# Routing logits from a folded gate matrix, with the up projection in f16 halves and U's matmuls behind the routing table

**Profiler page.** How to read it: one execution, slowest core, us unless ns; L and a number is a source line. 1 busy time by engine, 2 the same in 40 slices (tenths; PEclk the granted TensorE clock), 3 DMA queues, 4 the chain that set the end, 5 groups by cost and what they waited for, 6 DMA issues and landing times.

```text
span 420.7 us, 10739 instructions
## 1 busy us (share of the span) xinstructions
PE 334.4 (79%) x3231; PEld 258.5 (61%) x3232; DVE 274.4 (65%) x635; ACT 240.1 (57%) x516; POOL 144.2 (34%) x183
## 2 busy tenths in 40 slices
PE   4999972189999999989999999926988761866473
PEld 4367761188887998879887999923554320523353
DVE  2331169636776677656776666652676899779977
ACT  3246541336664576546664555543786998697262
POOL 2034624524545555454545555230000000451100
PEclk9995557579999999999999999985899997789588
DMA  7972158544562234522232222225000000012206
GB/s 216 416 239 84 51 221 259 109 140 132 148 151 50 55 97 102 136 56 51 40 51 49 41 43 47 38 25 199 2 2 0 0 0 1 2 51 75 76 0 199
DMA packets 29672, 38.44 MB, mean 91 GB/s; under 512 B 7958, under 2 KB 24918, under 8 KB 29398
## 3 DMA queue, kind: packets, MB, share of 16 engines
q1 hardware_dynamic: 21782, 26.94, 19.0%
q0 software_dynamic: 7872, 11.28, 14.4%
HBM read 24.25 MB, written 11.87 MB: 86 GB/s over the span
## 4 chain that ended last, share of the span: by engine, by line
PE 50%; DVE 21%; issue 12%; DMA 7%; ACT 5%; SPq 2%; POOLq 1%; DVEq 1%; POOL 0%; ACTq 0%
PE ps L1473 16%; PE ps L1457 13%; DVE peak L1237 3%; PE ps L1345 3%; DVE early L1256 3%; DMA x_rows<-early,row_of_result 3%; DMA early<-h_rows,row_now 3%; PE ps L1507 2%; PE ps L1354 2%; PE ps L1360 2%; PE ps L1337 2%; DVE early L1227 2%; PE ps L1540 2%; DVE early L1138 2%; DVE wdec L1227 1%
## 5 line engine op out<-in xcount | busy, mean ns | idle before, releaser
L778 ACT ACTIVATE early<-ps,b_now 128x128 f32<-128x128 f32 x256 | 79.9, 363 | 76.0 <-PE ps L1457 67.5
L1457 PE MATMUL ps<-early,w_area 128*128 128x128 f16 x1536 | 93.5, 222 | 5.7 <-issue 4.3
L1457 PEld LDWEIGHTS ps<-early,w_area 128*128 128x128 f16 x1536 | 89.2, 99 | 10.6 <-issue 8.3
L1473 PE MATMUL ps<-w_area,early 128*128 128x256 f16 x768 | 91.1, 273 | 1.2 <-DVE early L1140 0.6
L1473 PEld LDWEIGHTS ps<-w_area,early 128*128 128x128 f16 x768 | 71.7, 98 | 13.7 <-DVE early L1140 4.6
L623 POOL DMA_INDIRECT x_rows<-early,row_of_result x32 | 52.0, 1626 | 57.9 <-DVE early L1149 42.8
L1140 DVE TENSOR_TENSOR early<-early 128x256 f16<-128x256 f32 x128 | 54.5, 426 | 4.4
L1138 DVE CAST early<-early 128x256 f16<-128x256 f32 x128 | 40.3, 315 | 24.1 <-ACT early L778 23.6
L1540 PE MATMUL ps<-h_tok,w1qT 128*128 128x512 f16 x128 | 32.2, 403 | 19.9 <-DVE early L1229 13.7
L600 POOL DMA_INDIRECT early<-h_rows,row_now x32 | 32.4, 1011 | 24.8 <-POOL row_now L597 24.8
L1149 DVE SCALAR_TENSOR_TENSOR early<-ps,weight_now,peak 128x256 f32<-128x256 f32 x32 | 15.5, 484 | 35.8 <-PE ps L1473 35.8
(11 more groups left out here) (227 smaller groups left out, 522.2 us busy)
## 6 DMA issues: line engine op xcount, KB each, us to landing
w_area<-in_L_ffn_W_dram SPq DMA_DIRECT2D x8, 1024.0 KB, 5.4
wdec<-in_L_cond_W_dec_dram SPq DMA_DIRECT2D x1, 3855.0 KB, 17.2
x_sb<-in_x_dram SPq DMA_DIRECT2D x4, 512.0 KB, 4.9
h_rows<-h_cut SPq DMA_DIRECT2D x4, 512.0 KB, 3.0
x_rows<-x_sb SPq DMA_DIRECT2D x1, 2048.0 KB, 10.1
wdec<-in_L_ffn_w_dram SPq DMA_DIRECT2D x2, 1024.0 KB, 8.2
x_sb<-x_rows SPq DMA_DIRECT2D x8, 256.0 KB, 5.2
h_cut<-early POOLq DMA_DIRECT2D x8, 256.0 KB, 2.3
```

Of the source, the lines that this page charges most:

```text
L778: ins = act.activation(g32[v][:, f * P:(f + 1) * P], hidden(f), ACT.Gelu, bias=b1_now[:, u, f:f + 1], scale=1.0 / W_SCALE)
L1457: ins = pe.matmul(dst, w[u][:, c * F + f * P:c * F + (f + 1) * P], xgT[v][:, (part_x * DC + c) * P:(part_x * DC + c + 1) * P], start=(m == ...
L1473: ins = pe.matmul(ps[:, 4 + v, 0:D], g[v][:, f * P:(f + 1) * P], w[u][:, WN + f * D:WN + (f + 1) * D], start=(f == 0 and m == 0), stop=(f ...
```

**Timings so far.**

| what | value |
|---|---|
| median of 3 | 422.47 us |
| profiled execution, its span | 422.41 us, 420.7 us |
| PE, DVE, ACT, POOL busy | 79%, 65%, 57%, 34% |
| up, turn and logits loop (22.5 to 55 us), granted clock 31 to 55 us | 0.50 |
| L584 POOL low half of one tile of h, mean | 672 ns, x16 |
| L607 POOL four accumulating transfers | 68.69 to 77.59 us |
| BitNet weights, two loads of 1 MB, issue to landing (median) | 8.2 us |
| rows of x out, 2 MB, issue to landing | 10.1 us |

**Task.**

```python
dg, db, ug, ub = cond @ down_gamma, cond @ down_beta, cond @ up_gamma, cond @ up_beta
act = relu(x @ (down_project * dg + db))             # 64 columns
h = act @ (up_project * ug + ub) + x
logits = h @ Wg                                      # 8 experts
idx1, idx2 = the two largest logits; w1, w2 = their softmax shares, normalised
pos1 = (cumsum(mask1) - mask1)[idx1]; pos2 = (cumsum(mask2) - mask2 + sum(mask1))[idx2]
keep = pos < C                                       # C = 1024 slots of an expert
ye = gelu(xe @ W1 + b1) @ W2 + b2                    # on the rows of h sorted by expert
x = x + ye[idx1, pos1] * w1 * keep1 + ye[idx2, pos2] * w2 * keep2
U = (cond @ W_dec + b_dec).reshape(B, 257, 30)       # second layer
y = x @ (U[:256] @ V) + U[256] @ V
x = x + bit_linear(silu(conv(bit_linear(y, w1))), w2)
```

**Modification.** Wg is added to the down projection as 8 more columns, so act_x holds 64 rows of relu(down) and 8 rows of x @ Wg. A gate matrix of 72 x 8 (w_up @ Wg above an identity) then gives logits of a tile in one matmul. The up projection takes three f16 products of halves, two tiles to a PSUM bank. Running counts come from one scan and two matmuls, and one-hots are made per tile and choice by tensor_scalar. U's matmuls stand behind the slot table on TensorE. GpSimd's four accumulating transfers and their store come early, the rows of x go out after the last rows of h, and the absolute sums of the BitNet weights stand inside ScalarE's expert loop. The exponentials' normalisation is regrouped.

```diff
+            sp.wait_ge(tokens_in[0], 16)
+            sp.dma_start(h_rows[T:T + P, D:ROW], x_sb[:, 0, 0:2 * E]).then_inc(shares_out, 16)
+            sp.dma_start(x2_rows[T:T + 4 * P, :].rearrange("(p i) d -> p i d", p=P), x_sb[:, 0:4, :]).then_inc(x_rows_out, 16)
...
+            def save_h(n):
+                sp.wait_ge(h_low_cut, TPB // 2 * (n + 1))
                 sp.dma_start(h_by_tile[:, n * TPB:(n + 1) * TPB, 0:D],
                              h_cut[:, n * TPB:(n + 1) * TPB, :].bitcast(F32)).then_inc(h_rows_out, 16)
-                if n == 0:
-                    sp.dma_start(h_rows[T:T + P, 0:D], h_cut[:, 0, :].bitcast(F32)).then_inc(h_rows_out, 16)
-            sp.dma_start(x2_rows[T:T + 4 * P, :].rearrange("(p i) d -> p i d", p=P), x_sb[:, 0:4, :]).then_inc(x_rows_out, 16)
-            sp.dma_start(x2_by_tile, x_sb[:, :, :]).then_inc(x_rows_out, 16)
-            sp.dma_start(h_rows[T:T + P, D:ROW], x_sb[:, 0, 0:2 * E]).then_inc(shares_out, 16)
+
+            save_h(0)
+            sp.dma_start(h_rows[T:T + P, 0:D], h_cut[:, 0, :].bitcast(F32)).then_inc(h_rows_out, 16)
+            for n in range(1, NBLK - 1):
+                save_h(n)
             sp.wait_ge(shares_made, 2)
             sp.dma_start(h_by_tile[:, :, D:ROW], shares.rearrange("p i s e -> p i (s e)")).then_inc(shares_out, 16)
+            save_h(NBLK - 1)
+            sp.wait_ge(tokens_in[1], 16)
+            sp.wait_ge(tokens_in[2], 16)
+            sp.wait_ge(tokens_in[3], 16)
+            sp.dma_start(x2_by_tile, x_sb[:, :, :]).then_inc(x_rows_out, 16)
             sp.wait_ge(u_summed, 4)
             sp.wait_ge(u_bias_summed, 1)
...
+            pool.wait_ge(constants_made, 10)
+            pool.wait_ge(x_rows_out, 16)
+            for k in range(4):
+                pool.indirect_dma_start(out=x2_rows, out_offset=bass.IndirectOffsetOnAxis(ap=spare_rows[:, k:k + 1].bitcast(U32), axis=0),
+                                        in_=x_sb[:, k, :], in_offset=None, compute_op=ALU.add).then_inc(result_added[k % 2], 16)
+
+            for n in range(NBLK):
+                blk = slice(n * BLK, (n + 1) * BLK)
+                pool.wait_ge(relu_done, n + 1)
+                pool.wait_ge(act_high_cut, n + 1)
+                pool.tensor_tensor(act_lo[:, blk], act_x[0:H, blk], act_hi[:, blk], ALU.subtract).then_inc(act_low_cut, 1)
+
+            def cut_first_lo(step):
+                pool.wait_ge(w_scaled, step + 1)
+                part_of = slice(step * CK, (step + 1) * CK)
+                pool.tensor_tensor(w_lo[0][:, part_of], raw[0][:, part_of], w_hi[0][:, part_of], ALU.subtract).then_inc(w_low_cut, 1)
+
+            cut_first_lo(0)
+            cut_first_lo(1)
+            for j in range(PAIRS):
+                two = slice(2 * j, 2 * j + 2)
+                pool.wait_ge(h_high_cut, j + 1)
+                pool.tensor_tensor(h_cut[:, two, D:2 * D], h_tok[:, two, :], h_cut[:, two, 0:D], ALU.subtract).then_inc(h_low_cut, 1)
+                if j == 1:
+                    cut_first_lo(2)
+            cut_first_lo(3)
...
-            pool.wait_ge(hT_done, NT)
+            pool.wait_ge(up_summed, PAIRS)
             gather(0, 0, 0)
...
+                act.activation(act_x[0:H, blk], ps[0:H, 4, :], ACT.Relu).then_inc(relu_done, 1)
+                act.activation(act_hi[:, blk], ps[0:H, 4, :], ACT.Relu).then_inc(act_high_cut, 1)
+
+            def cut_h(j):
+                act.wait_ge(h_done, j + 1)
+                act.activation(h_cut[:, 2 * j:2 * j + 2, 0:D], h_tok[:, 2 * j:2 * j + 2, :], ACT.Copy).then_inc(h_high_cut, 1)
...
+            cut_first(0)
+            cut_first(1)
             act.wait_ge(logits_shifted, 2)
             act.activation(expd[:, :, :], shifted[:, :, :], ACT.Exp).then_inc(exp_done, 1)
             act.activation(exp2nd[:, :], gap[:, :], ACT.Exp).then_inc(exp_done, 1)
             act.activation(gelu_once[:, :], gelu_once[:, :], ACT.Gelu)
+            cut_h(0)
+            cut_first(2)
+            act.wait_ge(b1_turned, 1)
+            act.activation(b1T[:, :], ps[:, 7, 64:64 + E * FC], ACT.Copy).then_inc(b1_turned, 1)
+            cut_h(1)
+            cut_first(3)
+            act.wait_ge(b1_turned, 2)
+            act.activation(b1_now[:, 0, :], b1T[:, 0:FC], ACT.Copy).then_inc(w_high_cut, 1)
+            for j in range(2, PAIRS):
+                cut_h(j)
...
+                                if u == 0:
+                                    with act.If(n * TE + half_j == 1):
+                                        sum_bit_weights(v)
...
+            def copy_x_gate(n):
+                dve.wait_ge(down_summed, n + 1)
+                dve.tensor_copy(act_x[H:H + E, n * BLK:(n + 1) * BLK], ps[H:H + E, 4, :]).then_inc(x_gate_done, 1)
+
+            evac_x(2)
+            copy_x_gate(0)
+            dve.wait_ge(w_up_high_cut, 1)
+            dve.wait_ge(w_up_made, B)
+            dve.scalar_tensor_tensor(out=w_up_lo[:, :, :], in0=w_up[:, :, :], scalar=W_SCALE, in1=w_up_hi[:, :, :],
+                                     op0=ALU.mult, op1=ALU.subtract).then_inc(w_up_low_cut, 1)
...
+            def make_h(j):
+                two = slice(2 * j, 2 * j + 2)
+                dve.wait_ge(up_summed, j + 1)
+                dve.scalar_tensor_tensor(out=h_tok[:, two, :], in0=up_bank(j), scalar=1.0 / W_SCALE, in1=x_sb[:, two, :],
+                                         op0=ALU.mult, op1=ALU.add).then_inc(h_done, 1)
...
+            dve.tensor_tensor_scan(out=so_far, data0=carry, data1=masks[:, :], initial=0.0,
+                                   op0=ALU.mult, op1=ALU.add).then_inc(masks_summed, 1)
             dve.tensor_tensor(shifted[:, :, :], logit[:, :, :], bc(top[:, 0, :]), ALU.subtract).then_inc(logits_shifted, 1)
             dve.tensor_tensor(gap[:, :], top[:, 1, :], top[:, 0, :], ALU.subtract).then_inc(logits_shifted, 1)
-
-            dve.wait_ge(exp_done, 2)
-            link(dve.tensor_reduce(total[:, :], expd[:, :, :], AX.X, ALU.add))
-            link(dve.reciprocal(gate[:, 0, :], total[:, :]))
-            link(dve.tensor_tensor(gate[:, 1, :], exp2nd[:, :], gate[:, 0, :], ALU.mult))
-            link(dve.scalar_tensor_tensor(out=denom[:, :], in0=gate[:, 0, :], scalar=1e-9, in1=gate[:, 1, :], op0=ALU.add, op1=ALU.add))
-            link(dve.reciprocal(inv_denom[:, :], denom[:, :]))
-            link(dve.tensor_tensor(share[:, :, :], gate[:, :, :], inv_denom[:, :].unsqueeze(1).to_broadcast([P, 2, NT]), ALU.mult))
-            mark(dve.tensor_tensor(share_one, mask[:, 1, :, :], bc(share[:, 1, :]), ALU.mult))
-            link(dve.tensor_tensor(shares[:, :, 1, :], mask[:, 0, :, :], bc(share[:, 0, :]), ALU.mult))
-            dve.tensor_tensor(shares[:, :, 1, :], shares[:, :, 1, :], share_one, ALU.add).then_inc(shares_made, 1)
-            dve.wait_ge(shares_made, 1)
-            dve.tensor_scalar(shares[:, :, 0, :], shares[:, :, 1, :], 1.0 / W_SCALE, None, ALU.mult).then_inc(shares_made, 1)
+            make_h(0)
+            make_h(1)
...
             link(dve.tensor_tensor(hi_k[:, :, :], hi_f[:, :, :], away[:, :, :], ALU.add))
 
-            dve.wait_ge(h_done, NT)
+            for j in range(2, PAIRS):
+                make_h(j)
...
-                mark(dve.tensor_tensor(hot_lo[:, c, :, :], iota16[:, :].unsqueeze(1).to_broadcast([P, NT, P]),
-                                       lo_f[:, c, :].unsqueeze(2).to_broadcast([P, NT, P]), ALU.is_equal))
-                link(dve.tensor_tensor(hot_tok[:, c, :, :], iota16[:, 0:NS].unsqueeze(1).to_broadcast([P, NT, NS]),
-                                       hi_k[:, c, :].unsqueeze(2).to_broadcast([P, NT, NS]), ALU.is_equal))
-                dve.tensor_tensor(hot_tok[:, c, :, :], hot_tok[:, c, :, :], row_number[:, c, :].unsqueeze(2).to_broadcast([P, NT, NS]),
-                                  ALU.mult).then_inc(one_hots_made, 1)
-
-            dve.wait_ge(places_summed, 2)
-            link(dve.tensor_reduce(counts[:, :], ps[0:1, 7, 0:2 * NT * E].rearrange("p (n e) -> p e n", e=E), AX.X, ALU.add))
-            link(dve.tensor_scalar(queue_len[:, :], counts[:, :], float(CAP), float(P - 1), ALU.min, ALU.add))
+                for i in range(NT):
+                    dve.tensor_scalar(hot_lo[:, c, i, :], iota16[:, :], lo_f[:, c, i:i + 1], None, ALU.is_equal).then_inc(one_hots_made, 1)
+                    dve.tensor_scalar(hot_tok[:, c, i, :], iota16[:, 0:NS], hi_k[:, c, i:i + 1], row_number[:, c, i:i + 1],
+                                      ALU.is_equal, ALU.mult).then_inc(one_hots_made, 1)
...
-            def up(i):
-                pe.wait_ge(w_up_made, B)
-                pe.wait_ge(relu_done, i // TPB + 1)
-                if i >= 2:
-                    pe.wait_ge(h_done, i - 1)
-                pe.matmul(ps[:, 5 + i % 2, 0:D], actT[:, i * P:(i + 1) * P], w_up[:, i // TB, :], start=True, stop=True).then_inc(up_summed, 1)
-
-            def turn_h(i):
-                pe.wait_ge(h_done, i + 1)
-                pe.wait_ge(xT_half0, NBLK)
```

(188 more changed lines are left out.)

79 lines of the change are left out of this document (33 added, 46 removed).

**Outcome.** Slower: a run takes 2.8% more time than it did.

The kernel became slower: 436.39 us (median of 4, 435.84 to 438.13) against 423.42 us for the kernel before on the same chip; ratio 1.0283, interval 1.0223 to 1.0342. The profiled spans are 434.0 and 420.7 us.

The account below looks back on a forecast made before the run. A serial chain up to the second tile's turn bounds the kernel, with U's return as new limit: back near 78 us plus 10.1 us turns the tile near 88.3, 2 us earlier; 422.5 - 2.0 = 420.5 us, range 411 to 428.

Parts of the forecast that it names:

- U's return would be the new limit: Before the expert loop: U's matmuls stand behind the table, GpSimd waits for U's return, forecast near 78 us.
- a move of the logits by 28 us: Routing: logits whole near 27 us instead of 55, but the plan only from 81.2 to near 68 us.
- The 17 us: SyncE's queue, from rows of x out near 61 us to U back near 78; 22.5 us before, less contention expected.
- 12 us (66 to 78): End of U's round trip: weights sent at 66 us, U back near 78 us.
- the table of slots near 63 us: VectorE's routing: after the up projection near 41 us come places, h, shares and 64 one-hots, table near 63 us.
- U summed and the BitNet weights sent near 66 us: TensorE and SyncE's queue: U's matmuls stand behind the table near 63 us; BitNet weights follow the rows of x at 66 us.
- up projection at 42.05 us against 41: TensorE: up projection waits for GpSimd's low half, behind four accumulating transfers, so it starts near 41 us.
- places, h, shares and 64 one-hots: VectorE's work from the up projection near 41 us to the table near 63 us, given no separate lengths.
- The register loads, gather and landing: From U back near 78 us to the second tile turned near 88.3 us: 10.1 us, as before (80.2 to 90.3).
- The forecast's other side, 428 us: Queue takes the old 22.5 us, transfers keep their length: U back near 86, turn near 96 us; slower by over 0.5% given 0.32.
- the forecast had 6.5: GpSimd's four accumulating transfers, 8.9 us before, estimated at 6.5 us with VectorE quiet.
- The sums of the BitNet weights inside the expert loop: ScalarE: the absolute sums move into the expert loop and should fit its idle time.

**Why the prediction was wrong.**

The main cause of the loss is that the matmuls of U, the second layer's generated weight, were moved behind the slot table on TensorE. GpSimd does not enter the expert loop until U has gone to device memory and come back turned, and this return, once U is summed, takes 11.4 us (84.3 to 95.7). With that one move undone in the changed kernel the ratio to the kernel before fell from 1.028 to 1.002; with that one move made in the kernel before, the ratio rose to 1.019 (medians 424.67 and 434.39 us). The second cause is why the earlier logits did not pay for the move: VectorE's routing was held up by GpSimd's cuts into low halves. Inside the changed kernel the two weigh about the same: without those cuts, and with U left behind the table, the ratio was 1.0045.

The profiles show that nearly all of the loss lies before the start of the expert loop. The start is the turn (the transposition on TensorE) of the second tile's gathered rows; the first W2 pass is the 24 matmuls behind it:

| kernel | U's first matmul, us | second tile turned, us | first W2 pass, us | span less turn, us | span, us |
|---|---|---|---|---|---|
| before | 61.5 | 90.33 | 2.79 | 330.4 | 420.7 |
| changed | 79.5 | 102.54 | 4.32 | 331.5 | 434.0 |
| changed, U ahead of the one-hots | 61.4 | 94.66 | 2.79 | 330.4 | 425.1 |
| before, U behind the one-hots | 76.8 | 100.81 | 5.30 | 333.5 | 434.3 |
| changed, activations cut first | 72.5 | 96.50 | 4.12 | 331.5 | 428.0 |
| changed, low cuts dropped | 70.6 | 95.40 | 4.46 | 332.0 | 427.4 |
| changed, U ahead and low cuts dropped | 53.3 | 81.69 | 2.79 | 330.2 | 411.9 |

- **That U's return would be the new limit: right, and the strongest part of the forecast.** It named GpSimd's wait for U as what sets the expert loop, and said that a move of the logits by 28 us would not move the plan by as much. The 17 us it gave from the store of the rows of x to U's return held where U is ready in time: with U ahead of the one-hots it was 17.5 (70.43 to 87.95). With U behind the table it was 26.7 (68.97 to 95.7), since the queue stood with nothing to do: in the changed kernel the DMA share from 79.5 to 84.3 us was 0.00. From U summed to U back the forecast had 12 us (66 to 78) and the changed kernel took 11.4; that these agree is partly luck, as the forecast counted from the rows of x.
- **The failed step: the table of slots near 63 us, so U summed and the BitNet weights sent near 66 us.** The table came at 80.5 us and the weights went out at 84.5 us. The start was as forecast (up projection at 42.05 us against 41), but from there to the table the forecast had 22 us and the changed kernel took 38.5. With GpSimd's low cuts dropped the same stretch took 27.9 us (43.7 to 71.6). So 5.9 us were missing from the sum even with GpSimd quiet, and 10.6 us are GpSimd holding VectorE up: a 128x32 operation of the places took 5.80 us instead of 0.18, and the shares took 7.4 us (59.7 to 67.2) instead of 2.5. The forecast gave places, h, shares and 64 one-hots no lengths of their own, so which of them it had too short is open; the one-hots alone took 11.9 us (67.4 to 79.3), where six broadcast instructions had taken 9.3. That GpSimd's cuts would slow VectorE stood in no term of it.
- **Why VectorE was slow.** With GpSimd's low cuts dropped, the 5.80 us fell to 0.18 and the kernel from ratio 1.028 to 1.0045. With GpSimd cutting the activations' low halves ahead of its four accumulating transfers, so that the routing came sooner, VectorE's next such operation met an unbroken run of GpSimd's cuts, 40.3 to 58.1 us, and took 16.38 us for 128x16 elements. The page "SBUF — State Buffer" of the Trainium skill, section "SBUF: two separate sides", says that VectorE and GpSimd share a pair of ports under an exclusive lock, which VectorE needs in its two-port modes or, against a GpSimd operation that reads SBUF, with two SBUF inputs. The traces agree as to who is held: the 16.38 us operation has two SBUF inputs, while six additions of x to h, with one input in PSUM, took 3.68 us both beside GpSimd's cuts and with them dropped, and a reciprocal with one input kept its 0.25 us. Whether the 5.80 us operation, which has one SBUF input, ran in a two-port mode is not shown.
- **The register loads, gather and landing: forecast 10.1 us, measured 6.8** (95.7 to 102.5). The old 10.1 held about 1 us of waiting for the plan, which now was long done, and a gather that landed in 5.2 us where the new one took 2.8. This was not foreseen; it went the other way and hid 3.3 us of the miss.
- **The forecast's other side, 428 us, went the right way by terms that did not come true:** it lengthened the queue's 17 us by 5.5 and GpSimd's four accumulating transfers to 8.9 us. The transfers took 7.7 (33.0 to 40.7 us; the forecast had 6.5), the queue was idle when U was ready, and VectorE's lengths, which made the difference, it left as they were.
- **The sums of the BitNet weights inside the expert loop fitted, as forecast:** from the second tile's turn to the end the kernel before and the changed kernel with U ahead both take 330.4 us.
- **The rest of the loss, 1.1 us behind the turn, goes with TensorE's clock.** In the changed kernel the first W2 pass ran at a granted clock of 0.64 (in part at the lower of the two levels, 1.2 GHz, in part at 2.4 GHz), after a wait of 2.6 us for the gather; before, after a wait of 1.1 us, it ran at 1.00. An estimate from these: the 2.79 us of before at a clock of 0.64 make 4.4 us, and the pass took 4.32. In the other kernels the pass took 2.8 us where the wait ahead of the turn was 0.9 to 1.0 us, and 4.1 to 5.3 us where it was 2.9 to 4.1. No run changed this wait alone. By windows, the changed kernel first, then the kernel before:

```profile
79.50:84.30 4.80, 4.80 (x35) 1.37 (x34) 4.18 (x31) 1.71 (x3) 0.00 (x0) 0.71 0.00 0
...
103.00:107.40 4.40, 4.37 (x28) 3.35 (x29) 1.03 (x3) 0.00 (x0) 0.06 (x1) 0.64 0.13 35
```

```profile
90.80:93.50 2.70, 2.66 (x25) 2.40 (x26) 1.01 (x3) 0.00 (x0) 0.00 (x0) 1.00 0.00 0
```

(The columns are the stretch, its length, busy us of PE, PEld, DVE, ACT and POOL with their counts, granted clock, DMA share and GB/s.)

The earlier logits can pay once both obstacles are away. With U ahead of the one-hots and GpSimd's bulk cuts out of VectorE's way, which leaves the low halves of h and of the first expert out, the kernel took 414.8 us against 422.7. Not tried are a kernel that keeps those halves and moves the cuts elsewhere, and one that sends U ahead of the rows of x and the BitNet weights in SyncE's queue; even with U's matmuls ahead of the one-hots GpSimd's last wait was for U's return, at 87.95 us, 2 us behind the plan.

**What to carry to other kernels.**

When a chain is shortened, look for work that had been hidden in its idle time and has a long tail of its own: U's matmuls cost TensorE 3.5 to 6 us, but a round trip of 11.4 us or more through device memory hangs on them, so they belong as early as their inputs allow and not behind the chain. Price small VectorE operations by what GpSimd does at that moment, and keep GpSimd's bulk work out of the stretch in which VectorE is the critical path. Bring forward not only the work but whatever its first consumer waits for.

**What the hardware showed that was not expected.**

VectorE can be kept out for far longer than one GpSimd instruction: 5.80 us over the end of one cut and the three behind it, and 16.38 us over a run of cuts without a gap. In another stretch (60.0 to 62.1 us in the changed kernel) VectorE's operations took 0.94 and 1.07 us, each ending with one GpSimd cut of 1.1 us, so it did get in between. What decides between the two was not found. The page "SBUF — State Buffer" of the Trainium skill, section "SBUF: two separate sides", says that whichever operation starts first gets the shared pair for the whole instruction and the other blocks. The 0.94 and 1.07 us, each up to the end of one cut, agree with that; in the two long cases VectorE stayed out while GpSimd began one cut after another.

Many short VectorE instructions in a row are not cheap even when nothing holds them: of the 64, those of 128x128 f16 with one scalar advanced the chain by 0.16 us and those of 128x64 with two scalars, though half as large, by 0.21 us.
